# First maximum's keys of image 0 put ahead of the joint step of images 1 and 2, key weights cast ahead of image 1's square, spare matmuls taken out

## The chip, the cores and the metric

The kernel runs on one core of one Trainium2 chip. The metric is the device time of one execution in microseconds (us), the median over runs. The core's engines work side by side and meet only at semaphores: TensorE (PE; its weight loads are shown apart as PEld), VectorE (DVE), ScalarE (ACT), GpSimd (POOL), and SyncE (SP), which here only issues DMAs.

## The reference

Eight images of 64 channels and 32 x 32 pixels go through a block of linear attention and then through a binary convolution. Cut to what matters:

```python
xn = (x - mean) / sqrt(var + 1e-5) * g + b          # over the 64 channels of a pixel
q, k, v = split(einsum('bchw,oc->bohw', xn, w_qkv)) # 8 heads of 32 channels, N = 1024 pixels
q = q * 32 ** -0.5
k = softmax(k, axis=-1)                             # over the pixels
context = einsum('bhcn,bhdn->bhcd', k, v)
out = einsum('bhcd,bhcn->bhdn', context, q)
x1 = einsum('bchw,oc->bohw', out, w_out) + b_out + xn
y = conv3x3(sign(x1), sign(W))
result = batchnorm(y; gamma, beta) + x1             # statistics over all images and pixels
```

## The kernel before, in words

One program of hand-ordered instructions; each engine has its own list and works it off in order. An image lies in SBUF as 128 partitions x 512: the 64 channels of its upper half of pixels, and below them those of its lower half.

The eight images go through a pipeline. For image b:

- `center(b)` (PE) subtracts the mean by matmuls into the PSUM bank 2 + b % 2, `square(b)` (ACT) squares it, `variance(b)` (PE) sums the squares over channels into bank 6, `log_var(b)` and `inverse_std(b)` (ACT: Ln, then Exp) make `rstd`, and `normalise(b)` (DVE) makes `XN`. From image 1 on, `layer_step(b)` (PE) does the variance of image b and the centring of image b + 1 together, in eight interleaved matmuls (lines 775 and 777).
- `XN` is split into a bf16 high and a low part, `xs`. The high part of image 0 is made on DVE (`split_hi_first`, line 600), of the others on ACT (`split_hi`); the low parts are made on POOL (`split_lo`).
- `max_keys(b, t)` (PE, line 794) computes the high-part keys of the t-th half of the 256 key channels for all pixels into banks 0 and 1: two matmuls, from `wk_hi` and `xs`. `maximum(b, t)` (DVE, line 611) takes their maximum over the pixels. The two halves share the banks, so `max_keys(b, 1)` waits for `maximum(b, 0)`. `make_row(b)` (PE, line 803) and `max_row(b)` (DVE, line 618) put the maxima into the key weights as a row.
- `keys` (PE, line 822), `exp` (ACT, line 399), the low part of the exponentials (POOL or DVE), `context_high` and `context_low` (PE), `project`, `matrix` and `apply_matrix` (PE) follow, interleaved over images by the hand-written list. At the end come the sign, the convolution, the statistics and the output.

The weights are prepared at the start. `make_key_weights` (PE, line 950) multiplies the key weights with the scale of the layer norm; `high_key_weights` (ACT, line 368) casts them to bf16 (`wk_hi`); `low_key_weights` (DVE, line 584) takes what is left. `make_query_value_weights` (PE, line 958) does the same for queries and values.

The order around the change, on PE: `variance(0)`, `center(1)`, `make_key_weights()`, `keep_busy()` (four matmuls of a constant matrix, line 930, whose result is never read), `layer_step(1)`, `max_keys(0, 0)`, `make_query_value_weights()`, `max_keys(0, 1)`, `layer_step(2)`, `make_row(0)`. On ACT: `log_var(0)`, `inverse_std(0)`, `square(1)`, `high_key_weights()`, `tap_signs()` (line 388), `log_var(1)`, `inverse_std(1)`, `square(2)`. On DVE: `normalise(0)`, `split_hi_first()`, `low_key_weights()`, `maximum(0, 0)`, `normalise(1)`, `maximum(0, 1)`, `max_row(0)`.

`layer_step(1)` waits for the square of image 1, for `log_var(0)` (which frees bank 6), for `normalise(0)` (which frees the bank of image 2) and for the load of image 2. `max_keys(0, 0)` waits for `wk_hi` and for the high part of image 0.

Ahead of all this the program issues seven matmuls of the same constant matrix (line 991).

Of the kernel before, what the change touches and what calls it, by code (L numbers as in the profile page):

```python
# [5 lines left out]
def attention_then_binary_conv(nc, x, ln_g, ln_b, w_qkv, w_out, b_out, conv_w, bn_gamma, bn_beta, out):  # L6
# [6 lines left out]
    P = 128  # L13
# [23 lines left out]
    ACT_STATS = (2, 3)  # L37
    RECORDS = 4
    WARM = 7
    BUSY = 4  # L40
    MATRIX_BEFORE = 5

    x_d = x.rearrange("b c (g r) w -> b g c (r w)", g=HALVES)
# [5 lines left out]
    with ExitStack() as ctx:  # L49
        def sb(name, shape, dt=f32):  # L50
            return ctx.enter_context(nc.sbuf_tensor(name, shape, dt))
# [6 lines left out]
        mean_mat = sb("mean_mat", [P, P])  # L58
# [59 lines left out]
        ps = ctx.enter_context(nc.psum_tensor("ps", [P, 8, BANK], f32))  # L118
# [4 lines left out]
        def half(t):  # L123
            return slice(t * C, (t + 1) * C)
# [4 lines left out]
        def pc(b):  # L129
            return ps[:, 2 + b % 2, :]  # L130
# [51 lines left out]
        def wait_hi(engine, b):  # L182
            if b < 1:
                engine.wait_ge(hi_first, 1)
            else:
                engine.wait_ge(hi_ready, b)
# [149 lines left out]
        def _(act):  # L336
# [5 lines left out]
            def square(b):  # L342
                act.wait_ge(centered, b + 1)
                if b >= 2:
                    act.wait_ge(var_done, b - 1)
                nc.scalar.activation(sq[:, b % 2, :], pc(b), ACT.Square).then_inc(squared, 1)  # L346

            def log_var(b):
                act.wait_ge(var_done, b + 1)
                if b >= 2:  # L350
                    act.wait_ge(rstd_ready, b - 1)
                nc.scalar.activation(lnv[:, b % 2, :], pv, ACT.Ln, bias=eps[:, 0:1]  # L352
                                     ).then_inc(lnv_ready, 1)

            def inverse_std(b):
                act.wait_ge(lnv_ready, b + 1)
                if b >= 2:
                    act.wait_ge(scaled, b - 1)
                nc.scalar.activation(rstd[:, b % 2, :], lnv[:, b % 2, :], ACT.Exp, scale=-0.5).then_inc(rstd_ready, 1)  # L359
# [6 lines left out]
            def high_key_weights():  # L366
                act.wait_ge(wk_done, 1)
                nc.scalar.copy(wk_hi[:], wk_ps).then_inc(wkh_ready, 1)
# [16 lines left out]
            def tap_signs():  # L385
                act.wait_ge(wc_loaded, 16)
                for d in two:
                    nc.scalar.activation(wc_sign[:, d, :], wc_in[:], ACT.Sign).then_inc(wc_signed, 1)
# [38 lines left out]
            keep_query_value()  # L427
            log_var(0)
            inverse_std(0)
            square(1)  # L430
            high_key_weights()
            tap_signs()
            log_var(1)
            inverse_std(1)
# [314 lines left out]
        def _(pe):  # L749
# [18 lines left out]
            def layer_step(b):  # L768
                pe.wait_ge(squared, b + 1)
                if b:  # L770
                    pe.wait_ge(lnv_ready, b)
                    pe.wait_ge(scaled, b)
                pe.wait_ge(x_loaded[b + 1], 32)
                for h in two:
                    last_sum = nc.tensor.matmul(pc(b + 1)[half(h)], center_mat[half(1 - h), :],  # L775
                                                X[half(1 - h), b + 1, :], start=True, stop=True)
                    last = nc.tensor.matmul(pv[half(h)], mean_mat[half(h), 0:C], sq[half(h), b % 2, :],  # L777
                                            start=True, stop=True)
                last_sum.then_inc(centered, 1)
                last.then_inc(var_done, 1)  # L780

            def max_keys(b, t):
                if b + t:
                    pe.wait_ge(max_ready, NT * b + t)
                else:
                    pe.wait_ge(wkh_ready, 1)
                if b and t == 0:
                    pe.wait_ge(wkm_ready, b)
                if b == MATRIX_BEFORE and t == 0:
                    pe.wait_ge(mm_ready, 1)  # L790
                if t == 0:
                    wait_hi(pe, b)
                for h in two:
                    last = nc.tensor.matmul(k_ps[:, h, :], wk_hi[half(h), t * P:(t + 1) * P], xs[half(h), b, 0, :],  # L794
                                            start=True, stop=True)
                last.then_inc(k_ready, 1)
# [128 lines left out]
                if end == TAPS:  # L925
                    last.then_inc(conv_done, 1)

            def keep_busy():
                for _ in range(BUSY):
                    nc.tensor.matmul(ps[:, 7, 0:P], mean_mat[:], mean_mat[:], start=True, stop=True)  # L930

            def transpose_key_weights():
                pe.wait_ge(w_loaded, 16)
                pe.wait_ge(ln_loaded, 2 * 16)
                for t in range(NT):
                    nc.tensor.transpose(raw_ps[0:C, t * P:(t + 1) * P], w_in[:, NT + t, :], ident[:])
                nc.tensor.transpose(raw_ps[:, HID:HID + 2], ln_rows[:].rearrange("v d c -> v (d c)"), ident[0:2, 0:2]
                                    ).then_inc(kraw_done, 1)
# [7 lines left out]
            def make_key_weights():  # L946
                pe.wait_ge(wtk_ready, 1)
                pe.wait_ge(vec_ready, 1)
                pe.wait_ge(tk_built, 1)
                nc.tensor.matmul(wk_ps, t_keys[:].rearrange("c d s -> c (d s)"), w_t[:, 0:HID],  # L950
                                 start=True, stop=True).then_inc(wk_done, 1)

            def make_query_value_weights():
                pe.wait_ge(wtqv_ready, 1)
                pe.wait_ge(t_built, 2)
                pe.wait_ge(wkl_ready, 1)
                for j in range(2 * NT):
                    last = nc.tensor.matmul(o_ps[:, j // 2, (j % 2) * P:(j % 2 + 1) * P],
                                            w_t[:, HID + j * P:HID + (j + 1) * P],
                                            t_all[:].rearrange("c d s -> c (d s)"), start=True, stop=True)  # L960
                last.then_inc(wqv_done, 1)
# [34 lines left out]
            variance(0)  # L996
            center(1)
            make_key_weights()
            keep_busy()
            layer_step(1)  # L1000
            max_keys(0, 0)
            make_query_value_weights()
            max_keys(0, 1)
            layer_step(2)
# [121 lines left out]
```

## Time and profile before

| | us |
|---|---|
| median of 3 runs | 88.41 |
| lowest and highest | 87.74, 88.47 |
| the profiled execution, its whole time | 88.07 |
| its span, first to last instruction | 86.0 |
| mean granted TensorE clock over the span | 0.928 |

Busy shares of the span: PE 78%, PE weight loads 47%, DVE 65%, ACT 66%, POOL 53%. The profile follows one execution: a page that sums busy time by engine, stretch and line, a chain of waits followed back from the last instruction, and the timeline of single instructions. Its times count from the span's start. A matmul's record includes its way through the array, so records that follow each other overlap. The engine's idle time before an instruction stands in brackets, with what ended it.

### The profile page before, as it was taken

The page shows a single profiled execution, that of the slowest core. Times are in us where ns is not written, and L with a number is a line of the kernel's source. Part 1 is how long each engine was busy: PE and PEld are TensorE (multiplying, and loading weights), DVE is VectorE, ACT ScalarE, POOL GpSimd, SP SyncE. Part 2 cuts the span into 40 slices and gives each one's busy share as a digit, 9 for nine tenths or more (in the row PEclk, how much of TensorE's full clock was granted, in tenths as well). Part 3 has the DMA queues.
Part 4 walks back from the last instruction along what each step waited for, and adds up shares of the span by engine and source line. Part 5 has one row for each costly group of instructions (what it writes and reads, how often), then busy time and mean ns, then how long its engine had stood idle before and what let it go on. Part 6 is the DMA issues. An engine that isn't in the chain of part 4 may idle for free.

```text
span 86.0 us, 2339 instructions
## 1 busy us (share of the span) xinstructions
PE 67.2 (78%) x891; PEld 40.2 (47%) x891; DVE 55.5 (65%) x118; ACT 56.6 (66%) x101; POOL 45.5 (53%) x56
## 2 busy tenths in 40 slices
PE   5999687998998989999999999999999893000000
PEld 5933542653536628467377576675555342000000
DVE  3615668867677936969696896947162977299300
ACT  0516988899699987997976659584143970796000
POOL 6940052379699979899999598580000000053400
PEclk9999999999999999999999999999999999655555
DMA  0989761634597345098385549579309273018992
GB/s 5 227 252 231 209 210 35 122 68 94 91 189 59 68 89 98 1 183 69 75 170 110 110 79 196 126 161 263 76 0 201 51 170 78 0 39 238 245 351 103
DMA packets 14306, 11.06 MB, mean 129 GB/s; under 512 B 10744, under 2 KB 10808, under 8 KB 14296
## 3 DMA queue, kind: packets, MB, share of 16 engines
q1 hardware_dynamic: 12872, 9.33, 50.2%
q0 software_dynamic: 480, 1.20, 4.7%
q10 hardware_dynamic: 944, 0.39, 2.0%
q8 instruction: 7, 0.11, 0.6%
q14 instruction: 3, 0.02, 0.1%
HBM read 2.51 MB, written 2.10 MB: 54 GB/s over the span
## 4 chain that ended last, share of the span: by engine, by line
PE 67%; ACT 10%; DVE 8%; issue 7%; ACTq 1%; POOLq 1%; POOL 1%; DVEq 0%
PE ps L822 13%; PE ps L840 10%; PE ps L775 6%; PE ps L911 5%; PE ps L794 5%; PE ps L991 4%; PE ps L850 4%; PE ps L864 3%; DVE mx L611 3%; PE ps L875 3%; PE ps L894 3%; PE ps L923 3%; PE ps L764 2%; ACT E L399 2%; PE ps L803 2%
## 5 line engine op out<-in xcount | busy, mean ns | idle before, releaser
L278 POOL TENSOR_TENSOR E_lo<-E 128x512 bf16<-128x512 f32 x29 | 29.6, 1042 | 5.9 <-ACT E L399 5.8
L611 DVE TENSOR_REDUCE mx<-ps 128x1 bf16<-128x1024 f32 x16 | 19.6, 1225 | 4.2 <-PE ps L794 4.0
L399 ACT ACTIVATE E<-ps 128x512 f32<-128x512 f32 x32 | 17.4, 593 | 5.1 <-PE ps L822 5.0
L272 POOL TENSOR_TENSOR xs<-XN,xs 128x512 bf16<-128x512 f32 x8 | 9.3, 1160 | 8.2 <-DVE xs L600 5.6
L328 POOL DMA_DIRECT2D out<-X x3 | 1.7, 563 | 19.3 <-DVE X L745 19.2
L822 PE MATMUL ps<-wk_max,xs 64*128 64x256 bf16 x64 | 8.9, 272 | 0.5 <-DVE wk_max L618 0.2
L840 PE MATMUL ps<-E,XTS 128*64 128x256 bf16 x128 | 8.9, 279 | 0.0
L822 PE MATMUL ps<-wk_hi,xs 64*128 64x256 bf16 x64 | 8.8, 269 | 0.0
L822 PE MATMUL ps<-wk_lo,xs 64*128 64x256 bf16 x64 | 8.8, 269 | 0.0
L618 DVE SCALAR_TENSOR_TENSOR wk_max<-ps,row_masks,wk_hi 128x256 bf16<-128x256 f32 x8 | 3.9, 484 | 5.8 <-PE ps L803 5.8
L840 PEld LDWEIGHTS ps<-E,XTS 128*64 128x64 bf16 x128 | 6.5, 108 | 2.1 <-issue 1.7
L775 PE MATMUL ps<-X,center_mat 64*64 64x512 f32 x24 | 6.5, 612 | 1.1 <-DVE XN L595 1.1
L659 DVE SCALAR_TENSOR_TENSOR XR<-XP,vec,ps 128x1024 f32<-128x1024 f32 (+1 forms) x5 | 5.2, 1062 | 3.1 <-issue 2.0
L794 PE MATMUL ps<-xs,wk_hi 64*128 64x512 bf16 x32 | 6.2, 382 | 1.2 <-issue 0.7
L595 DVE TENSOR_TENSOR XN<-ps,rstd 128x512 f32<-128x512 f32 x8 | 5.5, 682 | 1.8 <-ACT rstd L359 1.8
L346 ACT ACTIVATE sq<-ps 128x512 f32<-128x512 f32 x8 | 4.7, 593 | 2.8 <-PE ps L755 2.8
L777 PE MATMUL ps<-sq,mean_mat 64*64 64x512 f32 x24 | 6.5, 614 | 0.0
L411 ACT ACTIVATE SG<-XR,vec 128x1024 bf16<-128x1024 f32 (+1 forms) x5 | 4.8, 982 | 2.2 <-DVE XR L659 1.8
L363 ACT ACTIVATE xs<-XN,row_masks 128x512 bf16<-128x512 f32 x7 | 5.7, 815 | 0.7 <-DVE XN L595 0.3
L352 ACT ACTIVATE lnv<-ps,eps 128x512 f32<-128x512 f32 x8 | 5.5, 690 | 0.8 <-PE ps L764 0.4
L745 DVE SCALAR_TENSOR_TENSOR X<-X,bn 128x1024 f32<-128x1024 f32 (+1 forms) x5 | 5.1, 1067 | 0.7 <-ACT X L531 0.6
L405 ACT COPY PT<-ps 128x256 f32<-128x256 f32 x8 | 2.9, 366 | 3.6 <-PE ps L850 3.5
(126 smaller groups left out, 122.4 us busy)
## 6 DMA issues: line engine op xcount, KB each, us to landing
XP<-XN SPq DMA_DIRECT2D x16, 128.0 KB, 2.8
X<-in_x SPq DMA_DIRECT2D x15, 128.0 KB, 3.2
X<-XR SPq DMA_DIRECT2D x4, 256.0 KB, 4.6
X<-XR SPq DMA_DIRECT2D x8, 128.0 KB, 2.4
out<-X SPq DMA_DIRECT2D x3, 256.0 KB, 3.7
out<-X POOLq DMA_DIRECT2D x3, 256.0 KB, 4.5
xs<-zero_rows SPq DMA_DIRECT2D x16, 1.0 KB, 1.7
out<-X SPq DMA_DIRECT2D x2, 128.0 KB, 2.5
```

The lines of the kernel that those rows point to most:

```text
L272: nc.gpsimd.tensor_tensor(xs[:, b, 1, :], XN[:, b, :], xs[:, b, 0, :], ALU.subtract).then_inc(lo_ready, 1)
L278: nc.gpsimd.tensor_tensor(e_bank(E_lo, b, i // 2, i % 2), e, e.bitcast(bf16)[:, 1::2], ALU.subtract).then_inc(elo_pool, 1)
L352: nc.scalar.activation(lnv[:, b % 2, :], pv, ACT.Ln, bias=eps[:, 0:1]).then_inc(lnv_ready, 1)
L363: nc.scalar.activation(xs[:, b, 0, :], XN[:, b, :], ACT.Identity, bias=MINUS, scale=KEEP).then_inc(hi_ready, 1)
L399: nc.scalar.activation(e_bank(E, b, g, h), ps[:, 4 + h, :], ACT.Exp).then_inc(exp_ready, 1)
L595: nc.vector.tensor_tensor(XN[:, b, :], pc(b), rstd[:, b % 2, :], ALU.mult).then_inc(scaled, 1)
L611: nc.vector.tensor_reduce(mx[:, b % 2, t:t + 1], k_ps.rearrange("p a n -> p (a n)"), AX.X, ALU.max).then_inc(max_ready, 1)
L775: last_sum = nc.tensor.matmul(pc(b + 1)[half(h)], center_mat[half(1 - h), :], X[half(1 - h), b + 1, :], start=True, stop=True)
L777: last = nc.tensor.matmul(pv[half(h)], mean_mat[half(h), 0:C], sq[half(h), b % 2, :], start=True, stop=True)
L794: last = nc.tensor.matmul(k_ps[:, h, :], wk_hi[half(h), t * P:(t + 1) * P], xs[half(h), b, 0, :], start=True, stop=True)
L822: last = nc.tensor.matmul(ps[:, 4 + h, k * HID:(k + 1) * HID], xs[half(h), b, e, token], weights[half(h), :], start=(i == 0), stop=(i == 2))
L840: nc.tensor.matmul(d_ps(b)[half(e)], XTS[:, b, e, k, half(h)], E[:, b % 2, h, k, :].bitcast(bf16)[:, 1::2], start=(k + h == 0), stop=False)
```

## The change

Three edits, two on PE and one on ACT:

- PE: `keep_busy()` and its definition and count are taken out.
- PE: `max_keys(0, 0)` stands ahead of `layer_step(1)` instead of behind it.
- ACT: `high_key_weights()` stands ahead of `square(1)` instead of behind it.

No wait is added or removed in any function, and no DMA is moved.

```diff
@@ scalar @@
             keep_query_value()
             log_var(0)
             inverse_std(0)
+            high_key_weights()
             square(1)
-            high_key_weights()
             tap_signs()
             log_var(1)
@@ tensor @@
-            def keep_busy():
-                for _ in range(BUSY):
-                    nc.tensor.matmul(ps[:, 7, 0:P], mean_mat[:], mean_mat[:], start=True, stop=True)
...
             variance(0)
             center(1)
             make_key_weights()
-            keep_busy()
+            max_keys(0, 0)
             layer_step(1)
-            max_keys(0, 0)
             make_query_value_weights()
             max_keys(0, 1)
             layer_step(2)
```

## Rows read from the trace of the kernel before

**Rows 1.** The page: busy share of each engine over the span.
```profile
PE 67.2 (78%) x891; PEld 40.2 (47%) x891; DVE 55.5 (65%) x118; ACT 56.6 (66%) x101; POOL 45.5 (53%) x56
```
**Rows 2.** Busy time by stretch: stretch, its length, busy us and count per engine, clock.
```profile
16.00:20.00 4.00, 3.88 (x40) 2.07 (x38) 3.11 (x6) 3.73 (x8) 2.29 (x3) 1.00 0.49 96
20.00:30.00 10.00, 9.24 (x132) 5.51 (x130) 7.45 (x11) 8.95 (x17) 9.30 (x10) 1.00 0.62 104
...
60.00:71.00 11.00, 10.70 (x188) 5.56 (x183) 6.12 (x12) 5.89 (x12) 0.00 (x0) 1.00 0.47 103
```
**Rows 3.** Chain of waits, 8 to 15 us: start, length, what.
```profile
10.12 0.25 issue
10.36 0.61 PE ps L775
...
11.82 1.23 DVE mx L611
13.04 0.60 DVE XN L595
13.65 0.25 issue
13.89 0.61 PE ps L775
```
**Rows 4.** Timeline of PE, 7.9 to 13.2 us: start, length, engine, line, work.
```profile
7.92 0.70 PE L950 MATMUL ps<-w_t,t_keys 64*128 64x256 f32 x2
8.55 1.16 PE L930 MATMUL ps<-mean_mat 128*128 128x128 f32 x8
10.36 0.61 PE L775 MATMUL ps<-X,center_mat 64*64 64x512 f32 x1 [0.65 <-DVE XN L595]
...
10.86 0.59 PE L777 MATMUL ps<-sq,mean_mat 64*64 64x512 f32 x1
11.38 0.39 PE L794 MATMUL ps<-xs,wk_hi 64*128 64x512 bf16 x2
11.61 1.05 PE L958 MATMUL ps<-t_all,w_t 64*128 64x128 f32 x8
13.10 0.39 PE L794 MATMUL ps<-xs,wk_hi 64*128 64x512 bf16 x2 [0.44 <-DVE mx L611]
```
**Rows 5.** Timeline of DVE, the same stretch.
```profile
9.41 0.69 DVE L595 TENSOR_TENSOR XN<-ps,rstd 128x512 f32<-128x512 f32 x1 [1.77 <-ACT rstd L359]
10.14 0.55 DVE L600 TENSOR_SCALAR xs<-XN,row_masks 128x512 bf16<-128x512 f32 x1
10.60 0.42 DVE L584 TENSOR_TENSOR wk_lo<-ps,wk_hi 128x256 bf16<-128x256 f32 x1
```
**Rows 6.** Timeline of ACT, the same stretch.
```profile
8.75 0.63 ACT L359 ACTIVATE rstd<-lnv 128x512 f32<-128x512 f32 x1
9.29 0.58 ACT L346 ACTIVATE sq<-ps 128x512 f32<-128x512 f32 x1
9.76 0.36 ACT L368 CAST wk_hi<-ps 128x256 bf16<-128x256 f32 x1
10.02 1.26 ACT L388 ACTIVATE wc_sign<-wc_in 64x576 bf16<-64x576 f32 x2
11.53 0.69 ACT L352 ACTIVATE lnv<-ps,eps 128x512 f32<-128x512 f32 x1 [0.26 <-PE ps L777]
12.25 0.63 ACT L359 ACTIVATE rstd<-lnv 128x512 f32<-128x512 f32 x1
```
**Rows 7.** Timeline of PE at 18.8 us: a maximum's keys straight ahead of a joint step.
```profile
18.84 0.38 PE L794 MATMUL ps<-xs,wk_hi 64*128 64x512 bf16 x2
19.15 0.64 PE L775 MATMUL ps<-X,center_mat 64*64 64x512 f32 x1
```
**Rows 8.** The loads of images 1 to 7: issue duration in ns, first and last issue.
```profile
L208 SPq DMA_DIRECT2D X<-in_x x14: 555/597/644, 2.8 to 11.1; - x14
...
DMA to landing us min/median/max: 2.2/3.0/5.2
```
**Rows 9.** Single lines of PE: duration in ns, min/median/max, first and last start.
```profile
L991 PE MATMUL ps<-mean_mat x14: 421/421/582, 1.1 to 4.0; 128*128 128x128 f32 x14
L755 PE MATMUL ps<-X,center_mat x8: 589/615/1035, 4.5 to 7.4; 64*64 64x512 f32 x8
L930 PE MATMUL ps<-mean_mat x8: 275/275/377, 8.6 to 9.4; 128*128 128x128 f32 x8
```
**Rows 10.** Busy time by stretch at the end, columns as in rows 2.
```profile
71.10:72.80 1.70, 0.24 (x2) 0.15 (x2) 1.65 (x3) 0.00 (x0) 0.00 (x0) 1.00 0.37 83
72.80:73.30 0.50, 0.38 (x2) 0.30 (x2) 0.00 (x0) 0.04 (x1) 0.00 (x0) 1.00 0.00 0
73.60:74.00 0.40, 0.00 (x0) 0.00 (x0) 0.00 (x0) 0.37 (x2) 0.00 (x0) 0.50 0.00 0
```

More of the change, by code:

```diff
@@ L39, in attention_then_binary_conv @@
     WARM = 7
-    BUSY = 4
     MATRIX_BEFORE = 5
```

## The prediction

> **What bounds the kernel now.** I read four views. The page first: PE is the busiest engine, with 78% of the span [rows 1]. Then the busy time by stretch, because a share of the span hides where it falls: from 16 us to 71 us PE has a matmul under way nearly all the time (3.88 of 4.00 us, 9.24 of 10, up to 10.70 of 11), while DVE, ACT and POOL all have more room or run only as fast as PE feeds them [rows 2]. So from 16 us on the kernel is a stream of PE work whose order is fixed, and what matters for an edit at 8 to 14 us is when that stream starts. The chain of waits says what sets this start: normalise(0), 0.25 us of issue, the joint step of images 1 and 2 at 10.36, the maximum of image 0 at 11.82, normalise(1), and the next joint step at 13.89 [rows 3]. Last I read the timelines of PE, DVE and ACT over this stretch [rows 4 to 6], to see which of two inputs of an instruction came last.
>
> The chain names the maximum, and here the reader should look twice. normalise(1) starts at 12.96. Its other input, inverse_std(1), runs from 12.25 to 12.88 [rows 6]. The maximum runs from 11.82 to 13.05 [rows 3], its tail overlapping the next instruction. The two inputs are thus 0.1 to 0.2 us apart: a tie. Behind inverse_std(1) stands log_var(1) at 11.53, which waited for line 777, the variance inside layer_step(1) [rows 6]. Whoever makes the maximum earlier at that step's expense trades one leg of the tie for the other.
>
> **Part 1, the spare matmuls.** Eight records from 8.55 to 9.71 [rows 4]. Nothing waits for them: the next matmul starts at 10.36, after 0.65 us of idle PE that normalise(0) ended [rows 4]. Taking them out frees nothing. Its price, if any, is in the clock (a rival below). Sum so far: 0.
>
> **Part 2, the cast ahead of the square.** wk_hi starts at 9.29 instead of 9.76, and ends at 9.65. The step from it to the next instruction is 0.26 us (9.76 to 10.02) [rows 6], so square(1) starts at 9.55 and ends at 10.13, 0.26 later than now. The tap signs stay at 10.02, as the same two instructions lie ahead of them. Who waits: max_keys(0, 0) needs wk_hi, but also the high part of image 0, which is done at 10.14 + 0.55 = 10.69 [rows 5]; wk_hi was ready at 10.12 in the old order too, so this edit brings nothing by itself. layer_step(1) needs the square; by part 3 it starts only at about 11.05, so 0.9 us of cover. Without that cover the square would end at 10.13 against normalise(0)'s 10.10, a loss of 0.03. low_key_weights sits behind the split on DVE and starts at 10.60 either way. Sum: 0.
>
> **Part 3, the keys ahead of the joint step.** PE takes matmuls in order, so layer_step(1), the two centring and two variance products that all later images stand behind, now waits for what max_keys(0, 0) waits for.
>
> - The high part of image 0 is done at 10.69 [rows 5]. From a DVE end to the released pair of this line is 0.05 us (maximum ends 11.82 + 1.23 = 13.05, the pair starts at 13.10 [rows 3, 4]). The pair starts at 10.74, against 11.38 now: 0.64 earlier.
> - From such a pair to the joint step behind it: 18.84 to 19.15, 0.31 us [rows 7]. layer_step(1) starts at 11.05 instead of 10.36: 0.69 later. Bounds: the shortest step behind this pair is 11.38 to 11.61, 0.23 us [rows 4], giving 0.61; the longest release is the one of the joint step itself, 10.10 to 10.36, 0.26 us [rows 3, 4], giving 10.95 + 0.31 = 11.26, 0.90 later. I take 0.69, since rows 7 are the same pair of functions.
> - The variance comes 0.69 later, and log_var(1) was waiting for it (0.26 us idle [rows 6]). It goes from 11.53 to 12.22, inverse_std(1) ends at 12.88 + 0.69 = 13.57, and normalise(1) can start 0.03 behind (as 9.38 to 9.41 for image 0 [rows 5, 6]), at 13.60 instead of 12.96: 0.64 later. With the 0.08 gap of now it is 0.69.
> - The maximum starts when its keys are there, 10.74 + 0.39 = 11.13, behind low_key_weights (10.60 + 0.42 = 11.02 [rows 5]). It runs from about 11.2 to 12.4, 0.64 earlier, and then DVE stands idle for 1.2 us, because normalise(1) is the next in its list. The gain of the moved keys ends there.
> - maximum(0, 1) is behind normalise(1) on DVE, so it is late by the same 0.64 to 0.69. Its keys are behind line 958 on PE, which goes from 11.61 to 12.30 and ends by 13.35 [rows 4]; the keys are there by about 13.75, and DVE asks for them at 14.2. Cover 0.5 us.
> - layer_step(2) waits for normalise(1) and goes from 13.89 to about 14.57. make_row(0) stands right behind it, then everything else. The stream of rows 2 starts 0.64 to 0.69 us late.
>
> Nothing on the way to 71 us runs by a clock of its own. The last input load is issued at 11.1 and lands 5.2 us later at the worst [rows 8], for image 7, whose centring is five joint steps away; no DMA is moved past another, and the low parts on POOL start from ACT's outputs, which move too. So the shift reaches the end whole. I take 0.7 us.
>
> **Sum.** 88.07 (the profiled execution; span 86.0 and 2.1 around it) + 0.7 = 88.8, span 86.7. The median of the runs shown is 0.34 above the profiled execution, so the forecast in its terms is 88.41 + 0.7 = 89.1 us, 0.8% slower. Bounds of the shift 0.5 to 0.9: 88.9 to 89.3. A measurement of this kernel can tell about 1% from no change; the forecast lies just inside that.
>
> **Rival A: the TensorE clock falls.** With the spares gone and the keys held until the split, PE has no matmul from 8.62 (7.92 + 0.70) to 10.74, 2.1 us; now the gap is 0.65 [rows 4]. For: at the end of the kernel PE did only four tiny matmuls after 71.1, 0.24 and 0.38 us of records in 2.2 us, and by 73.6 the granted clock was 0.50, the 1.2 GHz level [rows 10]. Against: the 1.5 us before 72.8 with little more than nothing on PE still show 1.00 [rows 10], and a shorter, fuller pause may pass. What a fall costs: at the start the matrix product of the spares takes 421 ns, later 275 [rows 9], though the clock column shows 1.00 already; the durations say the low level. From start to start it is (4.0 - 1.1) / 13 = 0.22 us against (9.4 - 8.6) / 7 = 0.12. A centring product takes 1035 ns at worst and 615 in the median [rows 9]. A joint step (0.5 us from first to last start, then 0.59 [rows 4]) becomes longer by 0.4 + 0.4 = 0.8 us, and the pair ahead of it by some 0.2. If the low level lasts over the second joint step, another 0.8, and line 958 at nearly twice its 1.05 us pushes the second pair of keys out of its cover by some 0.5. Together 1.0 to 2.3 us on top of 0.7, in the middle 1.6: 90.7 us. The Trainium skill, "TensorE: Matmul & The Clock Gate", Part 1 (What's actually happening), says the same in general: the array is throttled by default and recent activity releases it. By that rule alone, spare matmuls in a waiting stretch are worth having, and the sum would be 90.7 instead of 89.1. Chance 0.22.
>
> **Rival B: not slower, the shift is absorbed.** It needs a stage behind 14 us whose start doesn't hang on normalise(1) and which already sets the pace. Place: PE between 20 and 30 us, where it has 0.76 us without a matmul [rows 2]. If those gaps are ended by POOL's low parts (busy 9.30 of 10 us there) working on a lead they keep, a late PE would find them shorter. It decides if POOL's lead is over 0.7 us. Against: POOL's work on image 0 starts from ACT's exponentials, which shift too. Result 88.4. Chance 0.12.
>
> **Rival C: faster.** One mechanism: the maximum, 1.23 us of the chain [rows 3], is what really holds normalise(1), and the joint step has slack. Then the maximum 0.64 earlier brings up to 0.6: 87.8. It decides only if inverse_std(1) is ready before 12.9, that is, if the joint step isn't held for the split; yet the split ends at 10.69 and the step starts now at 10.36, so even a keys pair of no length costs 0.33. Chance 0.06.
>
> **How the numbers follow.** The forecast case (0.5 to 0.9 us slower) has 0.60 and gives 89.1. The range reaches down to B (88.4) and up to the middle of A (90.7); it leaves out C and half of A, 0.17. Its own range is 88.9 to 89.3. Over 1% slower means above 89.29: the larger half of A (0.20) and, as the forecast is at 0.8% with some 0.3% of scatter between measurements, a little over a third of the forecast case (0.22): 0.42. Over 1% faster means below 87.53, which even C does not quite reach: 0.05. Within 1%: 0.53.
>
> **What would show it.** Right: line 794 starts near 10.75 and line 775 near 11.05; the maximum ends near 12.4 and DVE then idles for about 1.2 us before normalise(1), ended by ACT's rstd; the next joint step starts near 14.6; span 86.7. Clock: if A holds, a granted clock of 0.50 somewhere in 9 to 16 us, or line 775 records near 1000 ns. B shows as a joint step at 14.6 and a convolution that starts no later than now. The prediction is wrong if the first joint step isn't held by the split, if normalise(1) doesn't follow rstd, or if the shift shrinks on the way.

## The result and the profile after

The changed kernel takes 90.3 us (median of 4 executions, 90.05 to 91.09) beside 88.44 us of the kernel before (4 executions). The ratio is 1.023, 95% interval 1.018 to 1.028: slower, by about 1.9 us in the medians. The profiled execution took 90.21 us with a span of 88.2, against 88.07 and 86.0 before.

One thing is needed to read the numbers below: ratios leave out executions that lie over 1.5% above the fastest of the same kernel, and a loss of TensorE's clock can put an execution there, so for kernels that lose it only sometimes I give the single executions too.

The page after, the slices of the span (40 slices of 2.2 us; PEclk is the granted clock of TensorE in tenths):

```profile
span 88.2 us, 2323 instructions
PE 68.7 (78%) x883; PEld 40.5 (46%) x883; DVE 55.7 (63%) x118; ACT 56.5 (64%) x101; POOL 45.5 (52%) x56
...
PE   5997299999899999999989999999999983100000
...
PEclk9999965579999999999999999999999999855555
```

The busy shares answer to [rows 1] and say nothing. The line PEclk does: three slices from 11 us on stand at 6, 5 and 5, which is the 1.2 GHz level, right behind the slice in which PE's busy share is 2. (The fives at the end stand behind PE's last work, as in [rows 10].) Busy time by stretch of the kernel after shows the edges (columns as in [rows 2], the clock is the last but two):

```profile
8.00:10.00 2.00, 0.36 (x2) 0.00 (x0) 0.82 (x2) 1.97 (x5) 0.00 (x0) 1.00 0.97 237
...
11.50:12.00 0.50, 0.50 (x8) 0.00 (x0) 0.50 (x1) 0.00 (x0) 0.16 (x1) 0.71 0.58 184
12.00:18.00 6.00, 5.97 (x31) 3.11 (x29) 3.16 (x6) 4.50 (x8) 1.15 (x1) 0.50 0.37 87
18.00:18.50 0.50, 0.50 (x9) 0.39 (x6) 0.47 (x4) 0.28 (x1) 0.00 (x0) 0.50 0.03 2
18.50:19.00 0.50, 0.50 (x9) 0.29 (x5) 0.50 (x1) 0.00 (x0) 0.00 (x0) 0.96 0.45 102
```

PE did nothing from 8.4 to 10.57, then worked without a break, and its clock fell to the low level between 11.5 and 12 and came back near 18.5.

PE's timeline after, which answers to [rows 4]; line numbers have moved (793 is the keys for a maximum, 774 and 776 the joint step, 953 the query and value weights, 802 the row of maxima). The joint step is four matmuls in the program, two of line 774 and two of line 776; the profile shows each fp32 matmul as two records, hence eight:

```profile
7.66 0.70 PE L945 MATMUL ps<-w_t,t_keys 64*128 64x256 f32 x2
10.57 0.39 PE L793 MATMUL ps<-xs,wk_hi 64*128 64x512 bf16 x2 [2.21 <-DVE xs L599]
10.89 0.64 PE L774 MATMUL ps<-X,center_mat 64*64 64x512 f32 x1
...
11.39 0.73 PE L776 MATMUL ps<-sq,mean_mat 64*64 64x512 f32 x1
12.04 1.64 PE L953 MATMUL ps<-t_all,w_t 64*128 64x128 f32 x6
...
13.91 0.63 PE L793 MATMUL ps<-xs,wk_hi 64*128 64x512 bf16 x1
14.52 1.08 PE L774 MATMUL ps<-X,center_mat 64*64 64x512 f32 x1
...
15.45 1.06 PE L776 MATMUL ps<-sq,mean_mat 64*64 64x512 f32 x1
16.43 0.40 PE L802 MATMUL ps<-ident_bf,mx 128*128 128x128 bf16 x2
```

And DVE's, which answers to [rows 5]:

```profile
9.15 0.69 DVE L594 TENSOR_TENSOR XN<-ps,rstd 128x512 f32<-128x512 f32 x1 [1.76 <-ACT rstd L358]
9.88 0.55 DVE L599 TENSOR_SCALAR xs<-XN,row_masks 128x512 bf16<-128x512 f32 x1
...
11.00 1.23 DVE L610 TENSOR_REDUCE mx<-ps 128x1 bf16<-128x1024 f32 x1 [0.24 <-PE ps L793]
13.57 0.69 DVE L594 TENSOR_TENSOR XN<-ps,rstd 128x512 f32<-128x512 f32 x1 [1.35 <-ACT rstd L358]
14.59 1.23 DVE L610 TENSOR_REDUCE mx<-ps 128x1 bf16<-128x1024 f32 x1 [0.33 <-PE ps L793]
```

Two things are to be seen. The order costs what the working said: the keys are held by the split (2.21 us idle, ended by line 599), the joint step stands behind them, the maximum comes early, and DVE then idles 1.35 us until inverse_std(1). And the second joint step, at 14.52, consists of records of 1.06 to 1.11 us where [rows 4] have 0.6.

**A clock of the kernel's own.** normalise(0) starts at 9.41 us in the trace before and at 9.15 after, before any edit can act, so ends of spans compare poorly. I count from the start of normalise(0) to four later starts: normalise(1), the first and second max_row (wk_max), and bn_aggr near the end. In us; the last column is the difference of bn_aggr to the kernel before.

| profiled execution | normalise(0) at | normalise(1) | max_row(0) | max_row(1) | bn_aggr | difference |
|---|---|---|---|---|---|---|
| before | 9.41 | 3.55 | 5.83 | 11.46 | 63.00 | |
| changed | 9.15 | 4.42 | 7.72 | 13.74 | 65.27 | +2.27 |
| changed, again (e5) | 9.20 | 4.37 | 7.67 | 13.73 | 65.25 | +2.25 |
| changed + 4 spares (e1) | 8.90 | 4.30 | 6.59 | 12.22 | 63.75 | +0.75 |
| changed + 8 spares (e3) | 9.18 | 4.30 | 6.60 | 12.22 | 63.76 | +0.76 |
| changed + 2 spares (e10) | 9.29 | 4.31 | 6.60 | 12.23 | 63.76 | +0.76 |
| changed + 2 spares, middle (e11) | 9.46 | 4.31 | 6.60 | 12.23 | 63.76 | +0.76 |
| before - spares (e2) | 9.77 | 3.55 | 5.83 | 11.46 | 63.00 | 0.00 |
| before - spares (e12) | 9.01 | 3.54 | 6.83 | 14.61 | 66.21 | +3.21 |
| before, joint step held (e4) | 8.72 | 4.02 | 6.30 | 11.93 | 63.47 | +0.47 |
| the same - spares (e6) | 9.00 | 4.23 | 7.52 | 13.56 | 65.09 | +2.09 |
| before, cast ahead (e7) | 9.93 | 3.54 | 5.83 | 11.45 | 62.96 | -0.04 |
| joint step apart (e8) | 9.79 | 3.09 | 5.37 | 11.00 | 62.93 | -0.07 |
| the same, signs apart (e9) | 9.52 | 3.09 | 5.37 | 11.00 | 62.53 | -0.47 |

Executions with the same order and the clock at 1.00 agree to 0.01 us in this measure (before and e2; e1, e3, e10 and e11), which whole times, with a scatter of over 1 us, never do. The rest of the text leans on it.

### The profile page after: what moved, and what is told of

The parts are those of the page before. It is cut to its first block, busy times and chain, and to the rows that moved or that the text cites. A ratio compares the mean times of both kernels' runs of the same rounds, so it can differ in the third digit from the quotient of the medians.

```text
span 88.2 us, 2323 instructions
## 1 busy us (share of the span) xinstructions
PE 68.7 (78%) x883; PEld 40.5 (46%) x883; DVE 55.7 (63%) x118; ACT 56.5 (64%) x101; POOL 45.5 (52%) x56
## 4 chain that ended last, share of the span: by engine, by line
PE 69%; ACT 9%; DVE 7%; issue 6%; ACTq 1%; POOLq 1%; POOL 1%; DVEq 0%
PE ps L821 13%; PE ps L839 9%; PE ps L774 7%; PE ps L793 6%; PE ps L910 5%; PE ps L986 4%; PE ps L849 4%; PE ps L863 3%; PE ps L874 3%; PE ps L893 3%; PE ps L922 3%; PE ps L763 2%; PE ps L802 2%; PE ps L953 2%; ACT E L398 2%
## 5 line engine op out<-in xcount | busy, mean ns | idle before, releaser
L793 PE MATMUL ps<-xs,wk_hi 64*128 64x512 bf16 x32 | 7.3, 409 | 2.8 <-DVE xs L599 2.2
L776 PE MATMUL ps<-sq,mean_mat 64*64 64x512 f32 x24 | 7.5, 704 | 0.0
L774 PE MATMUL ps<-X,center_mat 64*64 64x512 f32 x24 | 7.5, 702 | 0.0
```

## The experiments

**e1, the four spares put back, both moves kept.**

```diff
             make_key_weights()
+            keep_busy()
             max_keys(0, 0)
             layer_step(1)
```

> The changed kernel with the four spare matmuls put back behind the key weights; both moves stay. Theory (the clock takes about two thirds of the loss, the joint step behind the keys the rest): the granted clock stays at 1.00 from 9 to 20 us, all line 775 and 777 records stay near 600 ns, and the time is 0.5 to 0.9 us above the kernel before, near 89.1. Rival 1 (all of the loss is the clock; the late joint step costs nothing): 88.4. Rival 2 (all of the loss is the order; the low clock fell into waits): 90.3, with the clock at 1.00.

Measured: 88.87 us (10 executions, 88.04 to 89.54) beside 88.38; ratio 1.0035, interval 0.999 to 1.008. The granted clock stayed at 1.00 and all joint-step records near 0.6 us. The timelines of DVE and then of PE in this kernel (lines 775 and 803 are the joint step and the row of maxima):

```profile
8.90 0.69 DVE L595 TENSOR_TENSOR XN<-ps,rstd 128x512 f32<-128x512 f32 x1 [1.77 <-ACT rstd L359]
...
10.74 1.23 DVE L611 TENSOR_REDUCE mx<-ps 128x1 bf16<-128x1024 f32 x1 [0.24 <-PE ps L794]
13.20 0.69 DVE L595 TENSOR_TENSOR XN<-ps,rstd 128x512 f32<-128x512 f32 x1 [1.23 <-ACT rstd L359]
```

```profile
10.31 0.39 PE L794 MATMUL ps<-xs,wk_hi 64*128 64x512 bf16 x2 [1.12 <-DVE xs L600]
...
14.15 0.61 PE L775 MATMUL ps<-X,center_mat 64*64 64x512 f32 x1 [1.12 <-DVE XN L595]
...
15.17 0.28 PE L803 MATMUL ps<-ident_bf,mx 128*128 128x128 bf16 x2
```

What follows: the order alone gives +0.75 us in the trace (normalise(1) 4.30 instead of 3.55 behind normalise(0)), and it is still +0.75 at bn_aggr: nothing is absorbed. The other 1.52 of the 2.27 us are gone with the spares back, two thirds of the loss, as the theory had it. The ratio by itself is too weak to show the 0.75 (it allows -0.1 to +0.7 us); the trace shows it.

**e3, eight spares.** The same edit with BUSY = 8.

> The changed kernel with eight spare matmuls, which reach from about 8.5 to 10.6 and fill nearly the whole pause. If four spares keep the clock, eight do nothing more: the same time as with four, near 89.1, clock 1.00. If with four the clock still falls in some executions, eight are faster than four by up to 1.2 us. If the spares run over the end of the split, the keys of image 0 start later than 10.75 and the time is above that with four by as much.

Measured: 88.88 us (10 executions), ratio 1.0077, interval 1.003 to 1.012; +0.76 us in the trace. Eight do what four do. This interval excludes 1, but so does that of e8 below, whose trace stands level with the kernel before; whole times alone don't carry a difference of this size. What carries it is that the four traces with this order and a clock of 1.00 (e1, e3, e10, e11) all stand at +0.75 or +0.76.

**e2 and e12, the spares alone taken out, in the old order.**

```diff
             make_key_weights()
-            keep_busy()
             layer_step(1)
             max_keys(0, 0)
```

> The kernel before with the four spare matmuls taken out and nothing moved. PE then has no matmul from about 8.6 to 10.36, 1.7 us instead of 2.2 in the changed kernel. Theory (a pause of this length is already enough): the clock falls near 12 us and the time is 1 to 1.5 us above the kernel before, 89.4 to 89.9. Rival (the pause needs the moved keys to become long enough): the clock stays at 1.00 and the time is 88.4.

> The kernel before without spares again, for more executions beside the kernel above. Before this run: two of ten executions lost the clock (89.44 and 91.35 us with mean clocks of 0.897 and 0.872). Theory (a pause of 1.74 us loses it seldom): 10 to 30% of the executions, median 88.3 to 88.7. Rival (whether it is lost hangs on the state of the chip from call to call): over half of them this time.

Measured: 88.68 us in e2 (10 executions, 87.61 to 91.35, ratio 1.0026, interval 0.997 to 1.008) and 89.09 us in e12 (12 executions, 88.05 to 91.21, ratio 1.005, interval 1.0004 to 1.010). My theory for e2, a certain fall, was wrong, and the rival too. The profiled execution of e2 kept the clock and equals the kernel before in every mark of the table, although PE paused 1.74 us. That of e12 lost it, with the same instructions:

```profile
9.95 0.61 PE L775 MATMUL ps<-X,center_mat 64*64 64x512 f32 x1 [1.74 <-DVE XN L595]
...
13.49 1.08 PE L775 MATMUL ps<-X,center_mat 64*64 64x512 f32 x1 [0.17 <-issue]
...
18.25 2.08 PE L976 MATMUL ps<-wo_heads,wqv 128*128 128x256 f32 x4
```

```profile
11.00:11.50 0.50, 0.50 (x8) 0.47 (x6) 0.09 (x1) 0.37 (x1) 0.50 (x1) 0.93 0.67 205
...
12.00:20.00 8.00, 7.80 (x38) 3.89 (x36) 5.66 (x10) 5.02 (x9) 2.12 (x2) 0.50 0.43 100
20.00:22.00 2.00, 2.00 (x19) 1.00 (x22) 0.00 (x0) 1.54 (x3) 1.33 (x3) 0.58 0.66 122
```

Here the order is that of the kernel before, so the +3.21 us are the clock and nothing else. By the stretches it stands at the low level from about 11.4 to 21.7 us, some 10 us, against some 7 in the changed kernel (11.7 to 18.5). Of the 22 executions, seven have a mean clock of 0.871 to 0.898, where the kernel before lies at 0.922 to 0.942 in all its 31 executions beside e1 to e4; four of the seven (0.871 and 0.872) took 91.0 to 91.4 us and the other three (0.895 to 0.898) 89.2 to 89.4, so the loss comes in at least two sizes. A pause of 1.74 us thus loses the clock in about a third of the executions. In e12 alone it was five of twelve, more than the theory's 10 to 30% and less than the rival's half.

**e4 and e6, the joint step held for the split with the keys still behind it; with spares and without.**

```diff
                 pe.wait_ge(x_loaded[b + 1], 32)
+                if b == 1:
+                    wait_hi(pe, 0)
```

> The kernel before, its spares and order kept, with one added wait: the joint step of images 1 and 2 also waits for the high part of image 0, as it does in the changed kernel, but the keys stay behind it. Theory (the loss of the order has two parts, the wait for the split and the pair of keys ahead): the step starts at 10.75 to 10.95, 0.4 to 0.6 late, against 0.7 with the pair ahead; the time is 88.8 to 89.0. Rival (a late joint step is absorbed later): 88.4.

> The kernel before with the joint step of images 1 and 2 also waiting for the high part of image 0, the keys still behind it, and the spare matmuls out. The pause of PE is then about 2.1 us, as in the changed kernel, without the moved keys. Theory (the length of the pause decides over the clock, not the order): the clock falls in most executions, mean near 0.90, and the time is 1.2 to 1.6 us above the same kernel with spares (88.99 measured), 90.2 to 90.6. Rival (the moved keys matter for the clock): as seldom as in the old order without spares, two of ten, and a median near 89.1.

Measured: e4 88.99 us (10 executions), ratio 1.004, interval 0.999 to 1.009, +0.47 us in the trace. e6 89.47 us (4 executions, 89.02 to 90.16), ratio 1.017, interval 1.011 to 1.022. The first record of the joint step (line 777 in both), in e4 and then in e6, now ended by the split:

```profile
10.14 0.61 PE L777 MATMUL ps<-X,center_mat 64*64 64x512 f32 x1 [0.80 <-DVE xs L600]
```

```profile
10.42 0.61 PE L777 MATMUL ps<-X,center_mat 64*64 64x512 f32 x1 [2.12 <-DVE xs L600]
```

In e4 it starts 1.42 us behind normalise(0), in the kernel before 0.95. The 0.75 us of the order are thus 0.47 for the wait on the split and 0.28 for the pair of keys that stands ahead. Without spares two of the four executions lost the clock (mean 0.896 and 0.897), the profiled one among them, which stands at +2.09: 0.47 for the wait and 1.62 for the clock. The fall needs no moved keys; a pause of 2.1 us was enough in two of four. It was not the "most executions" and the 90.2 to 90.6 us of the theory.

**e5, the changed kernel again.** No edit.

> The changed kernel unaltered, beside the other kernels of this call, with more executions. Theory (the pause of 2.2 us always costs the clock): every execution has a mean granted clock near 0.90 and the median is 90.1 to 90.5. Rival (it depends on where in time the pause falls, as the two executions of ten with 0.897 and 0.872 of the kernel without spares in the old order suggest): some executions keep a mean clock of 0.92 to 0.945 and take 88.5 to 89.3.

Measured: 90.26, 91.17, 89.58 and 91.15 us, mean clocks 0.896, 0.923, 0.926 and 0.886, beside 88.15 of the kernel before. The trace repeats that of the first profile to 0.05 us at every mark. But one execution, 89.58 us at 0.926, looks like one that kept the clock, so "always" was too strong. With the first four (0.894 to 0.898) six of eight lost it by their mean clock; that of 91.17 us I can't place by its mean.

**e7, the cast alone ahead of the square.**

```diff
             inverse_std(0)
+            high_key_weights()
             square(1)
-            high_key_weights()
```

> The kernel before with the cast of the key weights ahead of the square of image 1 and nothing else. Theory (this edit is covered): the square ends 0.26 us later, at the same time as the first normalisation or up to 0.05 us behind it; the joint step starts 0 to 0.1 us later and the time is 88.4 to 88.5. Rival (the square is what the joint step waits for): 0.2 to 0.3 us later, 88.7.

Measured: 88.31 us (10 executions), ratio 1.003, interval 0.999 to 1.007; -0.04 us in the trace. This edit costs and brings nothing.

**e10 and e11, two spares: at the head of the pause, and in its middle.** e1's edit with BUSY = 2, and for e11 this:

```diff
             def keep_busy():
+                pe.wait_ge(wkh_ready, 1)
                 for _ in range(BUSY):
```

> The changed kernel with two spare matmuls instead of four, which end near 9.2 and leave PE without a matmul for about 1.6 us, a little less than the old order without spares (1.74 us, clock lost in two of ten executions). Theory (the longer the rest of the pause, the more executions lose the clock): none to two of ten with a mean clock under 0.90, the profiled one with 1.00 throughout, median 88.8 to 89.0 as with four. Rival (any shortening of the spares brings the loss back): most executions near 0.90 and a median over 90.

> The changed kernel with two spare matmuls that wait for the cast of the key weights, so that they run from about 9.7 to 10.2 and cut the pause of PE into two of about 1.3 and 0.4 us. With two spares at the head of the pause three of four executions took over 91 us, although the rest of the pause (1.6 us) was no longer than in the old order without spares (1.74 us), where eight of ten kept the clock. Theory A (the longest single pause decides): with 1.3 us at most nearly no execution loses the clock, median 88.8 to 89.0. Theory B (what PE does in all between the key weights and the keys decides, wherever it stands): as with two at the head, most executions above 90.5.

Measured: e10 took 88.59, 91.25, 92.46 and 91.01 us, e11 88.97, 91.32, 89.18, 88.92, 89.31 and 89.1 us (ratio 1.010 without the second, interval 1.004 to 1.016). Both profiled executions kept the clock and stand at +0.76. The keys in e10:

```profile
10.71 0.39 PE L794 MATMUL ps<-xs,wk_hi 64*128 64x512 bf16 x2 [1.57 <-DVE xs L600]
```

PE rests 1.57 us ahead of them, less than the 1.74 of e2 and e12, and yet three of four lost a lot: the theory that the length of the rest decides has failed, or four executions mislead. e11 lost one of six, which fits that the single longest pause matters (1.07 and 0.43 us there), but doesn't settle it. All kernels side by side, the pause of PE as their profiles show it, and as lost every execution with a mean clock below 0.90:

| kernels | pause, us | lost |
|---|---|---|
| e3 | 0.23 | 0 of 10 |
| e8, e9 (below) | 0.40 | 0 of 24 |
| before; e7 | 0.65 | 0 of 88; 0 of 10 |
| e4 | 0.80 | 0 of 10 |
| e11 | 1.07 and 0.43 | 1 of 6 |
| e1 | 1.12 | 0 of 10 |
| e10 | 1.57 | 3 of 4 |
| e2 and e12 | 1.74 | 7 of 22 |
| e6 | 2.12 | 2 of 4 |
| changed | 2.21 | 6 of 8 |

Which executions lose the clock stays open. The profiles hold a hint: of the seven with no spares in the pause or only two, the four that lost it have normalise(0) at 9.00 to 9.20 us, the three that kept it at 9.29, 9.46 and 9.77. That fits the rival of e5, that it depends on where in time the pause falls, but seven executions don't show it. Nor is the chip ruled out, as e2 and e10 ran on one, e11 and e12 on another, e5 and e6 on a third.

**e8 and e9, the earlier maximum without its price.** The joint step is taken apart; the query and value products stand where the spares stood.

```diff
-            keep_busy()
-            layer_step(1)
-            max_keys(0, 0)
             make_query_value_weights()
+            variance(1)
+            max_keys(0, 0)
+            center(2)
             max_keys(0, 1)
```

The wait for the low key weights in make_query_value_weights is dropped. In e8 both tap signs stand behind square(7), in e9 one stands ahead of log_var(1) and one behind inverse_std(3).

> A version meant to get the earlier maximum without its price. From the kernel before: the joint step of images 1 and 2 is taken apart into the variance of image 1, which needs only the square, and the centring of image 2, and the keys of image 0 stand between the two; the products of the query and value weights (1.05 us) stand in the pause instead of the spare matmuls, and no longer wait for the low key weights; the tap signs (1.26 us of ACT ahead of the logarithm of image 1) stand behind the square of image 7. Theory (the start of the second normalisation is a tie of the maximum and the chain over the variance, and both become 0.5 us earlier): from the start of the first normalisation to the start of the second 3.05 to 3.2 us instead of 3.55, the next joint step and all behind it 0.4 to 0.5 earlier, the time 87.9 to 88.0, clock as before. Rivals: the products are thinner work for PE than the spares and the clock falls (over 89.5); or the tap signs cost ACT the same later (88.4).

> The version with the joint step taken apart and the weight products in the pause, but with the tap signs placed otherwise: one of the two (0.63 us) in its old place, where ACT now idles 0.9 us ahead of the logarithm of image 1, the other ahead of the exponentials of image 1, where ACT idles 0.75 us. In the version before this one the lead of 0.46 us lasted until the fifth row of maxima and was gone at the sixth, just behind the two signs (1.25 us at 37.3). Theory (the signs there cost it): the lead of 0.4 to 0.46 us, counted from the start of the first normalisation, lasts to the end, and the time is 87.7 to 87.9 beside 88.15 to 88.4 of the kernel before. Rival (the lead is absorbed at that stage in any case, as POOL or DVE has the pace there): no lead at the end, 88.2 to 88.4.

Measured: e8 88.67 us (12 executions), ratio 1.004, interval 1.001 to 1.008. e9 88.09 us (12 executions) beside 88.41, ratio 0.998, interval 0.993 to 1.002. The timeline of e9, PE and then DVE:

```profile
8.57 1.05 PE L957 MATMUL ps<-t_all,w_t 64*128 64x128 f32 x8
10.02 1.07 PE L764 MATMUL ps<-sq,mean_mat 64*64 64x512 f32 x4 [0.40 <-ACT sq L346]
11.03 0.39 PE L794 MATMUL ps<-xs,wk_hi 64*128 64x512 bf16 x2
11.35 1.08 PE L755 MATMUL ps<-X,center_mat 64*64 64x512 f32 x4
```

```profile
9.52 0.69 DVE L595 TENSOR_TENSOR XN<-ps,rstd 128x512 f32<-128x512 f32 x1 [1.77 <-ACT rstd L359]
...
11.46 1.23 DVE L611 TENSOR_REDUCE mx<-ps 128x1 bf16<-128x1024 f32 x1 [0.34 <-PE ps L794]
12.61 0.68 DVE L595 TENSOR_TENSOR XN<-ps,rstd 128x512 f32<-128x512 f32 x1
```

normalise(1) comes 3.09 us behind normalise(0) instead of 3.55: both legs of the tie are shorter here, where e1, with the maximum alone earlier, gained nothing. In e8 the lead was 0.46 us at max_row(4) (27.15 us behind normalise(0), 27.61 before) and 0.05 at the next (33.08, 33.13), behind the two signs of 1.25 us on ACT; with the signs apart it lasts to the end, -0.47 us, the only version clearly below the kernel before. In whole times that is -0.3 us, inside the interval, and the median of 88.09 misses the 87.7 to 87.9 of the theory: no measurable gain is shown, only a lead in one trace. e8 missed its forecast of 87.9 to 88.0 as well; its rival on the tap signs is what the trace shows. Its median is even 0.5 us above the kernel before, where its trace says -0.07. Whole times also hold the stretch up to normalise(0), on whose way no edit stands and which scatters by over 1 us between profiled executions (last section). All 24 executions kept a mean clock of at least 0.924: products that the kernel needs anyway held the clock as the spares did, with 0.40 us of pause left.

## Why the prediction came out as it did

The measured 90.3 us lies in the stated range of 88.4 to 90.7, but the likeliest case, 89.1 with the clock kept, is not what happened. Rival A happened, to which I had given 0.22. The range holds the result only because it was stretched to the middle of that rival. By the steps:

- **The order, right and well sized.** Forecast +0.64 to 0.69, taken as 0.7; e1, e3, e10 and e11 show +0.75 and 0.76. The small miss is the release: from the split's end to the keys it took 0.14 us (10.43 to 10.57), where I had taken 0.05 from another wait. From the keys to the joint step 0.32, forecast 0.31. Behind normalise(0) the joint step starts at 1.74 us instead of 0.95, 0.79 later where I had 0.69.
- **The tie, right.** The maximum ends at 12.23, and DVE then waits 1.35 us for rstd, 1.23 with the clock kept in e1 (forecast about 1.2). Rival C, a faster kernel through the earlier maximum, needed the other leg not to move, and it moved.
- **The cast, right.** Forecast 0, measured -0.04 (e7).
- **Nothing absorbed, right.** +0.75 at normalise(1), +0.75 at bn_aggr, 59 us later (e1). Rival B is out.
- **The spares at 0 in the sum, wrong: the step that failed.** I priced their removal as "frees nothing", left the clock to a rival and held a pause of 2.1 us for probably short enough, because 1.5 us with hardly any work near the end of the trace still showed 1.00 [rows 10]. That row showed one execution; e2 and e12 show that a pause of 1.74 us keeps the clock in one execution and loses it in another. One row with 1.00 was no bound for the next. With seven of 22 losing it at 1.74 us, two of four at 2.1 (e6) and at least six of eight in the changed kernel, the fall was the likelier case.
- **Its price, right in the total, by luck in part.** Rival A said 1.0 to 2.3 us on top, in the middle 1.6; the difference of the changed kernel to e1 in the trace is 1.52. The terms were sized otherwise. The first joint step and the pair ahead were to cost 1.0; they cost 0.12 by normalise(1), as the clock fell only in the second half of that step (records of 0.71 to 0.73 us). The second joint step was to cost 0.8, if the low level lasted that long; it did, and from its start to the row of maxima it takes 1.91 us (14.52 to 16.43) instead of 1.02 (14.15 to 15.17 in e1), 0.89 more. The weight products of line 953 and the second pair of keys were to push for another 0.5; they cost nothing on the way, because they ran into the 1.12 us that PE idles there in e1, and the second joint step starts 0.95 us behind normalise(1) in both. The remaining 0.51, 0.12 up to max_row(0) and 0.39 up to max_row(1), stands in no term: the low level lasted to 18.5 us, beyond the steps that I had priced. The Trainium skill, "TensorE: Matmul & The Clock Gate", Part 1 (What's actually happening), has the array throttled unless recent activity releases it; the traces agree, 0.50 from 12 to 18 us behind the pause and 1.00 in e1 with the spares back, though e2's profile kept 1.00 behind 1.74 us.

## What to carry to other kernels

A matmul that is moved ahead brings its wait with it: everything behind it in PE's list then waits for that too, so ask first which steps in the list were ready earlier than the one moved. Where two inputs of an instruction arrive together, shortening one brings nothing; here only taking the joint step apart moved both. And spare matmuls in a pause are not always waste: before they go, price the clock as a term of the sum, and try needed products in their place, which held the clock here in all of 24 executions.

## What the runs showed of the hardware that I had not expected

The low clock is a matter of single executions: the same program kept it in e2's profile and lost it for some 10 us in e12's, +3.21 us. And most of the scatter between profiled executions up to normalise(0) comes from when the clock rises at the start. The clock column says 1.00 there, but the first products of line 755 (754 in the changed kernel) take up to 752, 892 and 1112 ns where 589 is the shortest (duration in ns, min/median/max, from e12, the changed kernel and e2):

```profile
L755 PE MATMUL ps<-X,center_mat x8: 589/615/752, 4.3 to 7.0; 64*64 64x512 f32 x8
```

```profile
L754 PE MATMUL ps<-X,center_mat x8: 589/615/892, 4.3 to 7.1; 64*64 64x512 f32 x8
```

```profile
L755 PE MATMUL ps<-X,center_mat x8: 589/838/1112, 4.3 to 7.8; 64*64 64x512 f32 x8
```

normalise(0) follows at 9.01, 9.15 and 9.77 us in the same sequence: 0.76 us between two executions of one program (e12 and e2), as much as the whole cost of the order. It holds over all 14 profiled executions: the longest of these records is 640 ns where normalise(0) starts at 8.72 and 8.90 us, 746 and 752 at 9.00 and 9.01, 892 to 939 from 9.15 to 9.20, 1036 and 1035 at 9.29 and 9.41, and 1112 or 1113 from 9.46 to 9.93. The last figure is what such a record takes at a granted clock of 0.50 (1.11 us in the changed kernel's second joint step). Counting from a mark behind that rise made differences of 0.05 us readable.
